# A four-layer graph network on one core: degree counts moved from the row expansion into two aggregation passes, expansion steps overlapped, x preloaded, second step tables made later

## The chip, the core and the metric

The kernel runs on one core of a Trainium2 chip. The metric is the device time of one execution in microseconds, the median of the runs; lower is better. The engines are PE (matrix products), DVE (vector), ACT (scalar), POOL (also the issuer of indirect DMAs) and SP (a queue that issues DMAs and waits).

## What is computed

6250 nodes with 256 features, 100000 edges (src, dst), the edges sorted by dst. Four layers follow each other, each behind a layer norm and a relu and each added to the residual x:

```python
edge_index = stack([src, dst])
h = relu(layernorm(x)); x = x + L0(h)   # h@W, then two hops of spmm with edge_weight: relu(w0*h1 + w1*h2 + h)
h = relu(layernorm(x)); x = x + L1(h)   # three GraphSAGE layers: h@W_self + (segment_sum(h[src], dst) * inv_deg)@W_neigh + bias
h = relu(layernorm(x)); x = x + L2(h)   # dinv[row]*dinv[col]-weighted segment_sum over row = src, @W + b, leaky
h = relu(layernorm(x)); x = x + L3(h)   # 16 relations, gated messages, segment_sum over dst
inv_deg = where(deg_dst > 0, 1/max(deg_dst, 1), 0);  dinv = where(deg_src > 0, 1/sqrt(max(deg_src, 1)), 0)
```

The degrees are counts: deg_dst of edges by dst, deg_src of edges by src. inv_deg is first used in the first GraphSAGE layer, dinv at the end of the third.

## The kernel before

**Tiling.** Nodes lie in 49 tiles of 128. Edges lie in 782 chunks of 128, one edge per partition; eight chunks are a chunk group (98 of them), and four groups fit into the tile `ring`, 32 slots of 256 features and some fields. A step is a pair of a chunk and a node tile that it touches; there are at most 831, run in 104 groups of eight (`GROUPS`, L31 and following). For each step the tables `tile_row`, `slot_row`, `need_row` and `free_row` say which tile, which slot, which chunk group must have arrived and when a slot is free. Table 0 is for the order by dst, table 1 for the order by src.

**Stages in order.** (1) Preparation, 0 to 191 us: the edges are loaded (`chunk_rows`), a counting sort by source tile ranks them (`mask`, `pick` on DVE, `body` on PE and ACT), and `find_steps(0)`, `find_steps(1)` (L932) make both step tables on DVE, one small operation after the other; PE turns them (L1390, L1394), SP writes them to DRAM and loads them as rows. (2) The input stage, 191 to 331 us: for each tile SP loads x into `nx` (L425, two buffers; a load waits for `norm` of two tiles before), DVE makes `stats`, `moments`, `rstd` and `norm`, ACT `std`, `relu` and the copies out of PSUM, PE turns the tile and multiplies it by the first layer's weight, and ACT puts the product into `acc` (`support`, L602). SP stores h to DRAM. (3) The row expansion, 331 to 1577 us (`expand`, L1113 on DVE and L1414 on PE): for every edge, in dst order, the row of its dst is made by a product of the turned one-hot with the tile in `acc`, scaled on ACT and scattered by POOL to the edge's place in src order, in `by_src`. (4) Seven passes of `sums(l)` (L1171 on DVE, L1459 on PE). Pass 0 reads the scattered rows in order; passes 1 to 6 gather their rows with one indirect DMA per chunk on POOL (`gathers`, L847). In each step PE multiplies the one-hot of the chunk (128 edges x 128 keys) by the chunk's rows, and DVE adds the product to its tile of `acc` or `keep`. Pass 1 is by src, pass 2 by dst. Between the passes there are stages over the 49 tiles (hop stage, SAGE1, SAGE2, SAGE3, conv).

**A step group of the expansion.** On DVE, in this order: `row_hot(g+1)` (one compare that makes eight one-hots, L1095 onehot), register loads, the copy of both halves of the turned one-hots out of PSUM (L1124), `count(g)`, four compares that make the digit one-hots of src and dst (`lo_hot`, `hi_hot`, both in `keep`), then eight adds into `ring` (L1135), each half behind PE's product. On PE: eight transposes (L1423), sixteen product instructions (L1433; an f32 product is two pairs of weight load and matmul), then sixteen small bf16 products (L1442) that add the counts of src and dst up in `degrees`. On ACT: `finish_rows` (eight scalings L658, a copy of the ranks L660) when the adds of a chunk group are done, then `clear_slots` (L648, L649) of the group three ahead, when the scatters of that slot have landed (`sorted_out`). On POOL: eight scatters per chunk group (L819), behind `rows_final`.

**What sets the order.** Each engine runs its own program in order, and waits are on semaphores written out by hand. The degrees are read out of PSUM behind the expansion (L1147, L1148), and `psem("degrees")` lets POOL copy the fields and SP load h into `keep`. The step tables of the source order must be in SBUF before anything of pass 0 starts.

## Time and profile before

| | |
|---|---|
| median of 3 runs | 9323.82 us (9323.41 to 9330.29) |
| the profiled execution's own time | 9329.61 us |
| its span | 9327.8 us |
| busy over the span | PE 5844.9 (63%), PEld 4265.4 (46%), DVE 5037.2 (54%), ACT 2185.0 (23%), POOL 5430.6 (58%) |
| granted TensorE clock, mean | 0.811 of 2.4 GHz |
| preparation; input stage | 191 us; 140 us |
| row expansion | 1246 us |
| pass 0; each of passes 1 to 6 | about 601 us; about 982 us |

PE is the time of matmuls, PEld that of weight loads, which partly overlap. A gap "issue" is one in which the engine waited for nothing that the profile shows. In the lists of instructions a line is: line of the kernel, engine, operation, out<-in, shape, count, busy us, mean ns of one, and the idle time of the engine before them with what ended most of it. Busy times of stages are given as us of each engine. The profiled execution is one run; its own time lies 5.8 us above the median.

### The profile page before, as it was taken

What the parts mean: (1) busy time and instruction counts of PE and PEld (TensorE: products, weight loads), DVE (VectorE), ACT (ScalarE), POOL (GpSimd) and SP (SyncE); (2) the same over time, 40 slices, a digit from 0 to 9 for tenths busy, and PEclk for the clock granted to TensorE, in tenths of its full rate; (3) what the DMA queues carried; (4) which work ended last, traced back from release to release, by engine and by line L of the source; (5) the groups of instructions that cost most, each with busy time, mean ns of one, the idle gap of its engine ahead of it and who ended that gap; (6) DMA issues with size and microseconds to landing.
All of it is one profiled execution on the core that took longest, in us unless ns stands there. A gap on an engine that the chain in (4) does not pass through costs nothing. (4 is left out here: it accounts for less than half of the span.)

```text
span 9327.8 us, 122876 instructions
## 1 busy us (share of the span) xinstructions
PE 5844.9 (63%) x21003; PEld 4265.4 (46%) x21004; DVE 5037.2 (54%) x10233; ACT 2185.0 (23%) x5885; POOL 5430.6 (58%) x5953
## 2 busy tenths in 40 slices
PE   6666665765666555556555566553556689976655
PEld 4444544553444444445444444442444444444444
DVE  7677776775444545554454445556444433334444
ACT  1444444332333410002000020001000034443332
POOL 0366665004777557775777757775777710027776
PEclk8777777998777788888887888886777799987777
DMA  1222223664333333333333333333333334333333
GB/s 37 79 86 86 86 82 120 189 191 137 105 105 105 115 119 105 105 105 100 105 105 105 106 98 105 105 105 111 104 105 105 105 128 136 135 123 105 105 105 116
DMA packets 570907, 1019.46 MB, mean 109 GB/s; under 512 B 107669, under 2 KB 395084, under 8 KB 570820
## 3 DMA queue, kind: packets, MB, share of 16 engines
q0 software_dynamic: 263648, 723.34, 25.8%
q1 hardware_dynamic: 295988, 288.31, 9.6%
q10 hardware_dynamic: 11184, 6.83, 0.3%
q8 instruction: 31, 0.51, 0.0%
q14 instruction: 56, 0.46, 0.0%
HBM read 757.50 MB, written 260.58 MB: 109 GB/s over the span
## 5 line engine op out<-in xcount | busy, mean ns | idle before, releaser
L1477 PE MATMUL ps_sum<-ring,onehot 128*128 x11648 | 3789.2, 493 | 2793.6 <-SPq L412 1361.7
L1477 PEld LDWEIGHTS ps_sum<-ring,onehot 128*128 128x128 f32 x11648 | 2876.3, 254 | 3706.0 <-issue 3148.4
L847 POOL DMA_INDIRECT ring<-table,stage x3920 | 3708.5, 946 | 1267.6 <-issue 1147.0
L1192 DVE TENSOR_TENSOR acc<-acc,ps_sum 128x256 f32 x4992 | 2098.3, 420 | 2623.8 <-PE ps_sum L1477 2011.3
L819 POOL DMA_INDIRECT by_src<-ring,stage x784 | 834.7, 1065 | 551.6 <-ACT stage L660 326.9
L1433 PE MATMUL ps_sum<-acc,keep 128*128 x1664 | 617.5, 551 | 473.7 <-DVE keep L1124 473.7
L847 POOL DMA_INDIRECT ring<-rel_table,stage x784 | 741.4, 946 | 281.2 <-issue 274.8
L1433 PEld LDWEIGHTS ps_sum<-acc,keep 128*128 128x128 f32 x1664 | 471.1, 290 | 603.3 <-issue 498.1
L631 ACT COPY stage<-D_idx 128x8 int32 (+1 forms) x294 | 57.2, 197 | 2826.0 <-PE ps_sum L1477 2824.5
L1379 PE MATMUL ps_sum<-ring,nhT 128*128 128x512 f32 x1568 | 711.1, 596 | 0.6
L862 POOL COPY acc<-zeros 128x256 f32 (+1 forms) x245 | 103.5, 423 | 1017.7 <-ACT nh L741 706.6
L1095 DVE TENSOR_TENSOR onehot<-ps_M,D_key 128x1024 f32<-128x1024 f32 x520 | 632.9, 1217 | 20.9 <-issue 20.2
L1192 DVE TENSOR_TENSOR keep<-keep,ps_sum 128x256 f32 x832 | 349.9, 421 | 528.2 <-PE ps_sum L1477 430.3
L658 ACT ACTIVATE ring<-ring,keep 128x256 f32<-128x256 f32 x784 | 323.4, 494 | 605.6 <-DVE ring L1135 605.6
L1135 DVE TENSOR_TENSOR ring<-ring,ps_sum 128x256 f32 x832 | 350.0, 421 | 179.1 <-PE ps_sum L1433 82.4
L1379 PEld LDWEIGHTS ps_sum<-ring,nhT 128*128 128x128 f32 x1568 | 287.2, 191 | 288.6 <-issue 271.3
L1095 DVE TENSOR_TENSOR onehot<-ps_M,early 128x1024 f32<-128x1024 f32 x312 | 380.7, 1221 | 50.3 <-ACT early L695 30.9
L1379 PE MATMUL ps_M<-W,nhT 128*128 128x256 f32 x1372 | 393.2, 412 | 4.5 <-issue 2.3
L617 ACT ACTIVATE ring<-ring,early 128x256 f32<-128x256 f32 x784 | 323.3, 494 | 231.9 <-DMA ring<-table,stage 230.7
L617 ACT ACTIVATE ring<-ring,D_w 128x256 f32<-128x256 f32 x784 | 323.3, 494 | 230.1 <-DMA ring<-rel_table,stage 229.5
L631 ACT COPY stage<-early 128x8 int32 (+1 forms) x196 | 38.1, 197 | 1391.0 <-PE ps_sum L1477 1362.9
L831 POOL CAST early<-ring 128x8 f32 (+1 forms) x98 | 18.7, 191 | 560.8 <-DMA ring<-by_src 560.8
(185 smaller groups left out, 3849.3 us busy)
## 6 DMA issues: line engine op xcount, KB each, us to landing
ring<-by_src SPq DMA_DIRECT2D x98, 1056.0 KB, 5.3
rel_table<-onehot SPq DMA_DIRECT2D x392, 256.0 KB, 2.1
ring<-table,stage POOLq DMA_INDIRECT x3920, 2.7
table<-nt SPq DMA_DIRECT2D x196, 128.0 KB, 1.7
by_src<-ring,stage POOLq DMA_INDIRECT x784, 2.4
ring<-rel_table,stage POOLq DMA_INDIRECT x784, 2.7
nx<-in_x_dram SPq DMA_DIRECT2D x96, 128.0 KB, 2.1
hD<-nh SPq DMA_DIRECT2D x49, 128.0 KB, 1.7
```

What stands on the lines that cost most here:

```text
L617: ins = nc.scalar.activation(ring[:, j, 0:D], ring[:, j, 0:D], ACT.Copy, scale=weight[:, ds(GROUP * LAP * i + j, 1)])
L631: nc.scalar.copy(stage[:, GROUP * k:GROUP * (k + 1)], table[:, ds(GROUP * LAP * i + GROUP * k, GROUP)]).then_inc(staged, 1)
L658: nc.scalar.activation(ring[:, slot, 0:D], ring[:, slot, 0:D], ACT.Copy, scale=record_row[:, ds(FIELDS * (at + j) + 2, 1)])
L819: nc.gpsimd.indirect_dma_start(out=by_src, out_offset=bass.IndirectOffsetOnAxis(ap=stage[:, slot:slot + 1], axis=0), in_=ring[:, slot, :], ...
L847: nc.gpsimd.indirect_dma_start(out=ring[:, slot, 0:D], out_offset=None, in_=table, in_offset=bass.IndirectOffsetOnAxis(ap=stage[:, slot:sl ...
L862: nc.gpsimd.tensor_copy(acc[:, ds(t, 1), :], wide(zeros)).then_inc(S.p.sem, 1)
L1095: return nc.vector.tensor_tensor(to, index.rearrange("p (o e) -> p o e", o=1).to_broadcast([P, GROUP, n]), values.rearrange("p (j o) -> p ...
L1135: nc.vector.tensor_tensor(a, a, ps_sum[:, j:j + 1, :], ALU.add).then_inc(row_added, 1)
L1192: nc.vector.tensor_tensor(a, a, ps_sum[:, j:j + 1, :], ALU.add).then_inc(added, 1)
L1379: ins = nc.tensor.matmul(to, h[:, k, :], w(k), start=(k == 0), stop=(k == 1))
L1433: ins = nc.tensor.matmul(ps_sum[:, HALF * h + j:HALF * h + j + 1, :], turned_hot[:, h, j * P:(j + 1) * P], acc[:, ds(t, 1), :], start=True ...
L1477: ins = nc.tensor.matmul(ps_sum[:, j:j + 1, :], onehot[:, GROUP * (k % 2) + j, :], ring[:, ds(slot, 1), 0:D], start=True, stop=True)
```

## The change

Degree counts no longer come from digit one-hots in the expansion. In passes 1 (by src) and 2 (by dst) PE multiplies each step's one-hot by a column of ones, once more per step, and adds the result into the column of the step's tile in `ps_h`. DVE copies the counts out behind each pass and makes `dinv` and `inv_deg` there. The expansion's order is changed on DVE and PE, so that half a group's turned copy and transposes stand between the halves of the group before. x is loaded in eight DMAs at the start into `acc`, where the input stage reads it. `find_steps(1)` and its tables are made in the middle of the expansion. Cut to its core:

```diff
@@ sync @@
+            sp.wait_ge(psem("x_clear"), 1)
+            for t in range(0, TILES, OUT_TILES):
+                whole = min(OUT_TILES, N // P - t)
+                sp.dma_start(acc[:, t:t + whole, :], x[t * P:(t + whole) * P, :].rearrange("(t p) d -> p t d", p=P)
+                             ).then_inc(x_in, 16)
+            sp.dma_start(acc[0:LAST_ROWS, TILES - 1, :], x[(TILES - 1) * P:N, :]).then_inc(x_in, 16)
             sp.wait_ge(others_in, 16 * 12)
...
-            walk_sp([("load", 3), ("store", 2)], dict(load=load_x, store=put_h))
+            step_tables(0)
+            walk_sp([("store", 2)], dict(store=put_h))
+            step_tables(1)
...
-            sp.wait_ge(psem("degrees"), 1)
+            sp.wait_ge(row_added, STEPS)
+            sp.wait_ge(rows_final, CHUNK_GROUPS)
@@ scalar @@
-            act.wait_ge(tile_in, 16 * 8)
+            act.wait_ge(tile_in, 16 * 4)
...
-            act.wait_ge(psem("deg"), 1)
-            nc.scalar.activation(dinv[:, :], dinv[:, :], ACT.Sqrt).then_inc(misc_act, 1)
+            act.wait_ge(tile_in, 16 * 8)
...
             stage_indices(S_idx, 1, S_w)
+            act.wait_ge(psem("deg"), 1)
+            nc.scalar.activation(dinv[:, :], dinv[:, :], ACT.Sqrt).then_inc(misc_act, 1)
@@ gpsimd @@
-            pool.wait_ge(psem("degrees"), 1)
+            pool.wait_ge(psem("rows_added"), 1)
@@ vector @@
-            find_steps(1)
             dve.wait_ge(gath, 16 * STEP_TILES)
...
-                        dve.wait_ge(S.load[b], 16 * i + 16)
...
+            dve.wait_ge(x_in, 16 * (TILES // OUT_TILES + 1))
...
-            low_digits(D_idx[:, 0:COLS], src_lo)
-            small(nc.vector.tensor_copy(dst_hi.bitcast(I32), record[:, :, 0]))
-            low_digits(dst_hi.bitcast(I32), dst_lo)
-            digits(dst_hi.bitcast(I32), dst_hi)
...
-            def expand(g, k):
+            def turned_copy(g, h):
+                dve.wait_ge(hots_turned, 2 * g + h + 1)
+                nc.vector.tensor_copy(turned_hot[:, h, :], hot_T[h][:, :]).then_inc(turned_out, 1)
+
+            def expand(g, k, later=2):
...
-                if not (isinstance(g, int) and g == GROUPS - 1):
-                    row_hot(g + 1, 1 - k)
...
-                for h in range(2):
-                    dve.wait_ge(hots_turned, 2 * g + h + 1)
-                    if not starts:
-                        dve.wait_ge(row_halves, 2 * (g - 1) + h + 1)
-                    nc.vector.tensor_copy(turned_hot[:, h, :], hot_T[h][:, :]).then_inc(turned_out, 1)
-                if not (isinstance(g, int) and g >= CHUNK_GROUPS):
-                    count(g)
                 dve.wait_ge(slots_ready, need)
                 for h in range(2):
                     dve.wait_ge(row_halves, 2 * g + h + 1)
...
                         nc.vector.tensor_tensor(a, a, ps_sum[:, j:j + 1, :], ALU.add).then_inc(row_added, 1)
+                    if later >= 1:
+                        turned_copy(g + 1, h)
+                if later >= 2:
+                    row_hot(g + 2, k)
...
+            for lo, hi in ((1, GROUPS // 4), (GROUPS // 4, GROUPS // 2 - 1)):
+                with dve.Fori(lo, hi) as i:
+                    for k in range(2):
+                        expand(2 * i + k, k)
+                if lo == 1:
+                    find_steps(1)
...
             dve.wait_ge(added, GROUP + 2 * STEPS)
+            small(nc.vector.tensor_copy(deg_src[:, :], degrees))
+            dve.sem_inc(psem("degrees"), 1)
+            small(nc.vector.tensor_scalar(dinv[:, :], deg_src[:, :], 1.0, None, ALU.max))
+            dve.sem_inc(psem("deg"), 1)
...
             dve.wait_ge(HOP.p.sem, HOP.p.at("clear", TILES - 1))
+            dve.wait_ge(misc_act, 2)
+            small(nc.vector.reciprocal(dinv[:, :], dinv[:, :]))
+            small(nc.vector.scalar_tensor_tensor(dinv[:, :], deg_src[:, :], 0.5, dinv[:, :], ALU.is_gt, ALU.mult))
             sums(2, D_key)
...
+                if l == 3:
+                    small(nc.vector.tensor_copy(dtmp[:, :], degrees))
+                    dve.sem_inc(psem("degrees"), 1)
...
@@ tensor @@
             def expand(g, k, more=True):
                 pe.load(row_tiles, tile_row[0][:, ds(GROUP * g, GROUP)])
                 for h in range(2):
                     pe.wait_ge(turned_out, 2 * g + h + 1)
...
                     ins.then_inc(row_halves, 1)
+                    if more:
+                        turn_hots(g + 1, 1 - k, h)
-                pe.wait_ge(hist_hots, g + 1)
-                for v in range(2):
-                    for j in range(GROUP):
-                        ins = nc.tensor.matmul(degrees[v], lo_hot[:, v, j, :], hi_hot[:, v, j, :], start=False, stop=False,
-                                               skip_group_check=True)
-                ins.then_inc(hist_used, 1)
...
             def sums(l):
+                if l in (1, 2):
+                    nc.tensor.matmul(ps_h[:, 0:P], zeros[:, 0:P], zeros[:, 0:P], start=True, stop=False,
+                                     skip_group_check=True).then_inc(psem("counts_clear"), 1)
...
+                        if l in (1, 2):
+                            pe.load(row_tiles, tile_row[n][:, ds(GROUP * g, GROUP)])
...
                             for j in range(h * HALF, (h + 1) * HALF):
+                                if l in (1, 2):
+                                    t = pe.snap(row_tiles[j], min_val=0, max_val=TILES - 1)
+                                    nc.tensor.matmul(degrees[:, ds(t, 1)], onehot[:, GROUP * (k % 2) + j, :], ones_f[:, :],
+                                                     start=False, stop=False, skip_group_check=True)
...
+                if l < 2:
+                    pe.wait_ge(psem("degrees"), l + 1)
```

## Rows read from the trace of the kernel before

**Rows 1.** Windows: us, busy of PE, PEld, DVE, ACT, POOL, clock, DMA, GB/s.

```profile
191.00:331.00 140.00, 91.84 (x296) 61.38 (x296) 61.66 (x205) 64.43 (x197) 0.00 (x0) 0.76 0.29 90
...
347.50:1577.00 1229.50, 743.94 (x4014) 601.10 (x4012) 920.54 (x1524) 517.52 (x1063) 834.66 (x784) 0.78 0.24 86
...
1589.00:2190.00 601.00, 422.41 (x1664) 306.29 (x1664) 463.85 (x937) 202.28 (x824) 31.07 (x192) 0.98 0.58 182
...
2209.00:3191.00 982.00, 585.08 (x1648) 445.03 (x1648) 461.69 (x922) 336.97 (x871) 741.47 (x784) 0.74 0.35 105
```

**Rows 2.** Waits of the expansion, 350 to 1560: total, times, longest.

```profile
ACT ring L658 <- DVE ring L1135: 591.5, 96, 15.3
...
POOL by_src L819 <- issue: 220.7, 690, 1.9
...
POOL by_src L819 <- ACT stage L660: 169.7, 80, 11.3
```

**Rows 3.** Timeline of an expansion step: start, us, engine, what, count, idle before.

```profile
902.00 0.60 PE L1423 MATMUL ps_h<-ident,onehot 128*128 128x128 f32 x4
...
903.77 3.30 ACT L658 ACTIVATE ring<-ring,keep 128x256 f32<-128x256 f32 x8 [5.31 <-DVE ring L1135]
...
905.31 0.97 POOL L819 DMA_INDIRECT by_src<-ring,stage  x1 [0.30 <-issue]
...
906.37 0.69 DVE L1124 COPY keep<-ps_T 128x512 f32<-128x512 f32 x1 [1.21 <-issue]
...
907.31 5.40 PE L1433 MATMUL ps_sum<-acc,keep 128*128 x16 [4.71 <-DVE keep L1124]
...
907.76 1.90 ACT L648 COPY ring<-zeros 128x2048 f32<-128x2048 f32 x1 [0.60 <-DMA by_src<-ring,stage]
...
907.98 1.65 POOL L819 DMA_INDIRECT by_src<-ring,stage  x1 [1.71 <-ACT stage L660]
...
911.13 4.36 DVE L1135 TENSOR_TENSOR ring<-ring,ps_sum 128x256 f32 x8 [0.26 <-PE ps_sum L1433]
```

**Rows 4.** Groups over the whole trace: busy us, mean ns, idle before.

```profile
L819 POOL DMA_INDIRECT by_src<-ring,stage x784 | 834.7, 1065 | 551.6 <-ACT stage L660 326.9 <-issue 224.7
...
L1095 DVE TENSOR_TENSOR onehot<-ps_M,D_key 128x1024 f32<-128x1024 f32 x520 | 632.9, 1217 | 20.9 <-issue 20.2 <-DVEq L78 0.3
...
L1095 DVE TENSOR_TENSOR keep<-iota,early 128x392 bf16<-128x392 f32 (+1 forms) x294 | 221.2, 780 | 0.0
...
L1095 DVE TENSOR_TENSOR keep<-iota,keep 128x1024 bf16<-128x1024 f32 x98 | 119.4, 1218 | 0.0
```

**Rows 5.** Timeline, first and last scatter.

```profile
347.53 1.03 POOL L819 DMA_INDIRECT by_src<-ring,stage  x1 [157.25 <-ACT stage L660]
...
1575.62 0.97 POOL L819 DMA_INDIRECT by_src<-ring,stage  x1 [0.30 <-issue]
```

**Rows 6.** Timeline of the preparation on DVE.

```profile
177.74 0.19 DVE L942 CAST keep<-keep 128x48 int32<-128x48 f32 x1
...
185.85 2.19 DVE L1017 TENSOR_SCALAR keep<-ring,keep 128x128 f32<-128x128 int32 x7
```

**Rows 7.** Input stage: the group of stats, and two lines of the timeline.

```profile
L1038 DVE BATCH_NORM_STATS2 st<-nx 128x6 f32<-128x256 f32 x49 | 20.9, 426 | 46.1 <-DMA nx<-in_x_dram 45.4 <-DVEq L78 0.6
...
251.01 0.16 DVE L1051 RECIPROCAL mv<-mv 128x1 f32<-128x1 f32 x1 [0.36 <-ACT mv L570]
...
252.85 0.16 DVE L1051 RECIPROCAL mv<-mv 128x1 f32<-128x1 f32 x1 [0.42 <-ACT mv L570]
```

**Rows 8.** Timeline of PE in pass 1 and 2; groups of the gate product.

```profile
2615.97 6.12 PE L1477 MATMUL ps_sum<-ring,onehot 128*128 x16 [4.00 <-ACT ring L617]
...
4307.66 1.99 PE L1477 MATMUL ps_sum<-ring,onehot 128*128 x8 [0.26 <-DVE acc L1192]
...
L1379 PEld LDWEIGHTS ps_M<-gw,nhT 128*128 128x128 f32 x196 | 29.9, 194 | 23.8 <-ACT onehot L768 11.5 <-issue 11.5 <-ACTq L78 0.9
...
L1379 PE MATMUL ps_M<-gw,nhT 128*128 128x16 f32 x196 | 25.7, 244 | 0.5 <-ACTq L78 0.5
```

More of the change, by code:

```diff
@@ L181, in gnn @@
         ones_b = sb("ones_b", [P, 1], BF16)
+        ones_f = sb("ones_f", [P, 1])
         zeros = sb("zeros", [P, D])
@@ L263, in gnn @@
         hot_T = [ps_T, ps_h]
-        degrees = [ps_M[:, 0, 64 * v:64 * v + TILES] for v in range(2)]
+        degrees = ps_h[:, 0:TILES]
         two_banks = [ps_sum[:, 4 * b:4 * b + 4, :].rearrange("p a b -> p (a b)") for b in range(2)]
@@ L419, in walk_sp @@
                 walk(sp, Steps(None, order), do)
-            def load_x(t, i, b):
-                n = rows_of(t)
-                if not first(t):
-                    sp.wait_ge(IN.v.sem, IN.v.at("norm", t - 2))
-                sp.dma_start(nx[b][0:n, :], node_rows(x, t, n)).then_inc(IN.load[b], 16)
             def put_h(t, i, b):
@@ L913, in digits @@
                 small(nc.vector.scalar_tensor_tensor(hi, places, float(E), hi, ALU.is_ge, ALU.add))
-                if lo is not None:
-                    low_digits(nodes, lo)
-            def low_digits(nodes, lo):
-                small(nc.vector.tensor_scalar(lo.bitcast(I32), nodes, P - 1, None, ALU.bitwise_and))
-                small(nc.vector.tensor_copy(lo, lo.bitcast(I32)))
             def cast(q):
@@ L1409, in _, with turn_hots, expand @@
             pe.wait_ge(IN.s.sem, IN.s.at("table", TILES - 1))
-            pe.wait_ge(tile_in, 16 * 8)
-            pe.wait_ge(psem("zeros"), 1)
-            nc.tensor.matmul(ps_M[:, 0, 0:P], zeros[:, 0:P], zeros[:, 0:P], start=True, stop=False,
-                             skip_group_check=True).then_inc(psem("hist_clear"), 1)
-            pe.wait_ge(psem("hist_clear"), 1)
-            def expand(g, k):
-                starts = isinstance(g, int) and g < 1
-                pe.wait_ge(row_hots, g + 1)
-                for h in range(2):
-                    if not starts:
-                        pe.wait_ge(turned_out, 2 * (g - 1) + h + 1)
-                    for j in range(HALF):
-                        ins = nc.tensor.transpose(hot_T[h][:, j * P:(j + 1) * P], onehot[:, GROUP * k + HALF * h + j, :],
-                                                  ident[:, :])
-                    ins.then_inc(hots_turned, 1)
+            pe.wait_ge(tile_in, 16 * 4)
+            def turn_hots(g, k, h):
+                pe.wait_ge(row_hots, g + 1)
+                for j in range(HALF):
+                    ins = nc.tensor.transpose(hot_T[h][:, j * P:(j + 1) * P], onehot[:, GROUP * k + HALF * h + j, :],
+                                              ident[:, :])
+                ins.then_inc(hots_turned, 1)
+            def expand(g, k, more=True):
                 pe.load(row_tiles, tile_row[0][:, ds(GROUP * g, GROUP)])
@@ L1428, in expand @@
                     pe.wait_ge(turned_out, 2 * g + h + 1)
-                    if not starts:
+                    if not (isinstance(g, int) and g < 1):
                         pe.wait_ge(row_added, GROUP * (g - 1) + HALF * (h + 1))
```

95 lines of the change are left out of this document (43 added, 52 removed).

## The prediction

> **What bounds the kernel now.** I read the windows of the stages first, then the waits of the expansion, then single instructions. The windows [rows 1] show that no engine is full anywhere in the stretches touched: the row expansion takes 1229.5 us with DVE at 921, POOL at 835 and PE at 744; pass 1 takes 982 us with POOL at 741 and PE at 585; the input stage takes 140 us with PE at 92. So each stage is bounded by a chain or by issue gaps, and the waits must say which. In the expansion POOL's waits [rows 2] are of two sorts: 220.7 us of issue gap, which belongs to each of its indirect DMAs, and 169.7 us for ACT's staged indices. ACT in turn waits 591.5 us for DVE's adds: DVE is the pacemaker. Over one step group its time adds up as: one-hot 1.22 us [rows 4], two copies of 0.69 and, the first, 1.21 us in which its sequencer loads registers, four counting compares in two pairs, and eight adds in 4.36 us [rows 3, 4]. The counting compares are 221.2 + 119.4 us over 98 groups, 3.5 us a group [rows 4]. Together 1.22 + 1.21 + 1.37 + 3.5 + 0.26 (the wait before the adds) + 4.36 = 11.9 us; the stage's 1229.5 us over 104 groups is 11.8. The sum closes, so this is one serial loop on DVE, with PE's sixteen product instructions (5.40 us [rows 3]) hidden behind the counting.
>
> **Expansion after the change.** DVE loses 3.5 us a group. New order: adds of half h of g, copy of half h of g+1, then the one-hot of g+2. PE now has product half 0, transposes of half 0 of g+1, product half 1, transposes of half 1. The DVE loop is 1.22 + 1.21 + 1.37 + 4.36 = 8.2 us if PE is never late. The tightest PE chain is one-hot ready, four transposes (0.60 us [rows 3]), product half 1 (half of 5.40, 2.7), first half 1 add: 3.3 us; in that time DVE has its register loads, half 0 adds and a copy, 1.21 + 2.18 + 0.69 = 4.1 us. So PE is in time, by 0.8 us. 104 groups are 849 us. That is less than POOL's own floor, so **POOL becomes the bound**. At the stage's end, without DVE beside them, its scatters take 0.97 us and 0.30 of issue gap, 1.27 us from start to start [rows 5]. The mean is 1.065 [rows 4] because those beside the counting compares, which read two tiles of SBUF, are longer (1.65 us in [rows 3]). With the compares gone I take 784 x 1.272 = 997 us. ACT between two groups has to wait for a scatter's landing (it clears from 907.76, 1.5 us after the last scatter of the group before ended at 906.28 [rows 3]), clear (1.9 + 0.2), scale eight chunks (3.3) and stage (0.18): 7.1 us against POOL's 10.2 us for a group, so it stays hidden, with 3 us to spare. The first scatter, at 347.5, I keep. The last one now ends at 1576.6 [rows 5]; after: 347.5 + 997 = 1344.5. **Gain 232 us.** The clearing of the accumulators on DVE then lies beside POOL's last groups.
>
> **Second step tables.** find_steps(1) leaves the serial preparation: from 177.74 to 185.85 DVE did nothing else [rows 6]. Its product is needed only at the source sort. The step-key subtraction behind it needs seven gathers that POOL issued before; should the last be in flight still, that takes a us of it back. **Gain 8.1 us.** Of its DMAs, one store and four row loads stand on SP's queue after the last store of h, with the sorted rows behind them, which wait for the end of the expansion anyway. In the middle of the expansion DVE is away for some 9 us once; PE's transpose waits behind it. By 8.2 against POOL's rate (10.2 x 98/104 = 9.6 us per step group) DVE is ahead by the ring's cleared slots, up to two groups, which covers it. Without that cover it costs 9 us.
>
> **Input stage.** stats waits 45.4 us in all for x, 1.8 us in every second tile [rows 7]. x now comes in eight DMAs, 6.4 MB: at the 90 GB/s that this whole stage drew [rows 1] that is 71 us, and the sort before it lasts over 150, so it is hidden. On SP's queue the eight issues stand ahead of the wait for the other edge rows and the dst copy, which are needed only after the sort. From the second tile of a pair the pace without load is known: reciprocals at 251.01 and 252.85 [rows 7], 1.84 us a tile. 49 x 1.84 = 90, and 5 us to fill: 95 against 138 (140 less the digit work). **Gain 43 us**; bounds 0 (all of PE's 92 us at 1.2 GHz: 92 x 0.76/0.5 = 140, the stage's length) and 45. I take the pace seen, since a PE that works more is granted more: pass 0 [rows 1]. The digit operations after the stage go too; the last table tiles lie over them, and I count nothing.
>
> **Counting on PE, passes 1 and 2.** Each step adds one product of the one-hot with a column of ones, and an f32 product is two instruction pairs: 16 pairs a group. No row shows this shape. Below: nothing, if they hide in the 4.00 us that PE waits in each group [rows 8]; no gain, since POOL, which sets the pass, is not touched. Above: weight load and matmul one behind the other, 0.194 + 0.244 us (the 16-column product [rows 8]), 7.0 us a group. The nearest rows are the transposes, also 128x128 f32 weights with a short stream: 0.60 us for four, 0.15 each, so 2.4 us a group; that is my value. PE's group is then 3.98 (2 x 1.99 at 2.4 GHz [rows 8]) + 2.4 + 0.5 (the gap of 0.26 before a half, twice) = 6.9 us. At pass 1's granted clock of 0.74, between 1.2 and 2.4 GHz, the sixteen took 6.12; 6.12 + 2.4 + 0.5 = 9.0. POOL allows 982/104 = 9.4. So both passes stay POOL's, and only the last burst behind the last gather grows: 3.5 us each, **7 us lost**. A PE that pauses less is also granted the fuller clock: where pass 0 left it gaps of (601 - 422)/104 = 1.7 us a group the row says 0.98 [rows 1]. Eight registers more per group are loaded on PE's sequencer in its wait. Between the passes two operations of the degree arithmetic now stand before the hop stage and four before the first aggregation stage. Six small ones at the 0.19 us of [rows 6], and a handover of the semaphore each time: **1.7 us lost**. One wait of DVE for the square root stands behind the hop stage, under ACT's last table tiles. ACT's square root waits behind them, before the hop stage's own; the extra wait queues nothing but that stage.
>
> Here the Trainium skill speaks against the change: TensorE: Matmul & The Clock Gate, Part 3 (row/col tiling, what overlaps), says that a weight load overlaps with matmuls in flight only when their row groups differ, and all loads here use the full array. By that rule a pair costs the sum of both. The trace disagrees for this kernel's wide products: eight pairs with loads of 0.19 and streams of 256 columns end in 1.99 us, 0.25 a pair. Whether the one-column form behaves so no row shows.
>
> **Sum.** -232 - 8.1 - 43 + 7 + 1.7 = -274.4 us against the profiled execution's own 9329.6 (span 9327.8): 9055. The median of the runs, 9323.8, is 5.8 below that: **9049 us**.
>
> **Rivals.**
> Weight loads don't hide (slower). In passes 1 and 2 a pair costs 0.438 us: 7.0 + 3.98 + 0.5 = 11.5 us a group, 1196 us a pass, 214 more than POOL's 982, twice: 9049 + 428 = 9477. It costs anything only from (9.4 - 4.5)/16 = 0.31 us a pair, and turns the sign at about 0.39 (137 us a pass, 1.3 us a group more). For it: the 16-column row, whose parts are that long. Against: transposes and wide products, both pipelined. Chance 0.07.
> PE at the lower clock. If the clock stays as low as now and the counts stretch with it (2.4 x 6.12/3.98 = 3.7), a group is 10.3 us: +91 us a pass at worst, 9231; half of that in one pass, 9095. For it: clock 0.74 in pass 1. Against: PE would then hardly pause. Chance 0.12.
> The steps don't overlap. If copy, products, second half of adds, one-hot and register loads still follow each other, a group is 0.69 + 5.4 + 2.18 + 1.22 + 1.21 = 10.7, 1113 us, 116 more than forecast: 9165. For it: PE's transposes wait for DVE's last operation of a group, in order ahead of product half 1. Against: the 0.8 us of slack above. Chance 0.11.
> That the counts are not removed from the expansion is not possible by the diff. The forecast has 0.70.
>
> **Range and chances.** A measurement of this kernel can tell about 0.2%, 19 us, from no change. The forecast's own bounds: input stage gain 0 to 45 (+43, -2), counts from nothing lost (-7) to a loss of 20 us (+13), step tables uncovered (+9), scatters 1.26 to 1.30 us each (-9, +22). Few of these meet: 9025 to 9105. Mild forms of the clock rival and a partly failing overlap take it to 9130. Faster holds all cases but the first rival, whose weaker form can end level: faster 0.90, same 0.03, slower 0.07.
>
> **What the profile would show.** Scatters at 0.97 + 0.30 throughout, POOL's wait for ACT's stage under 20 us, the expansion near 1015 us from first one-hot to last scatter: right. If that wait stays over 100 us, the overlap failed; PE's wait on DVE's copy tells where. In the input stage the wait for x must be gone and the reciprocals 1.8 us apart. In passes 1 and 2 the gathers must stay 1.25 us apart; if POOL waits for ACT's stage there and PE is over 95% busy, the counts are the bound and my sum is wrong by far more than all other terms.

## The result, and the profile after

The changed kernel takes **9272.88 us** (median of 5 runs, 9254.33 to 9279.92) against 9323.41 for the kernel before in the same rounds, a ratio of 0.9943 [0.9933, 0.9954]: 0.6% faster. The forecast was 9049, range 9025 to 9130. The sign was right, the size was not: 50 us came of a forecast 274. The profiled execution took 9279.92 us, its span is 9278.2 us, the mean granted clock 0.778 of 2.4 GHz (0.811 before).

Marks set in both traces say where it went. "Gain" is how much earlier the changed kernel is at that mark; the last column is the length of the part that ends there.

| mark, us | before | after | gain | part, before / after |
|---|---|---|---|---|
| first stats of the input stage | 191.61 | 183.95 | 7.7 | |
| copy of iota behind that stage | 331.27 | 275.69 | 55.6 | 139.7 / 91.7 |
| first scatter | 347.53 | 291.78 | 55.7 | |
| last scatter | 1575.62 | 1293.16 | 282.5 | 1228.1 / 1001.4 |
| first gather of pass 1 | 2209.22 | 1926.60 | 282.6 | |
| first stats of the hop stage | 3208.47 | 3142.64 | 65.8 | 999.3 / **1216.0** |
| first gather of pass 2 | 3326.03 | 3256.53 | 69.5 | |
| first operation of SAGE1 | 4317.85 | 4266.63 | 51.2 | 991.8 / 1010.1 |
| end (the run's own time) | 9329.61 | 9279.92 | 49.7 | |

Up to pass 1 the forecast comes out within a microsecond (232 + 8.1 + 43 = 283.1 against 282.6), in part by luck: the expansion gave 5.3 us less and the input stage 4.9 us more than forecast. Pass 1 then gives back 216.8 us and pass 2 18.3. The page's second section shows pass 1 at a glance: the clock digits of slices 10 to 13 (232 us each, so 2088 to 3015) are 5, the lower level, while PE's own are 8 and 9.

```profile
PE   6666656778989788887565565562555689975565
...
PEclk9988889965555677777888888886777799987777
```

The windows of input stage, expansion, pass 1 and pass 2, with the columns of [rows 1]:

```profile
183.00:276.00 93.00, 73.84 (x294) 45.22 (x294) 56.17 (x198) 63.95 (x196) 0.00 (x0) 0.94 0.21 69
...
291.78:1293.16 1001.38, 602.80 (x2444) 455.22 (x2442) 590.79 (x1159) 511.12 (x1065) 760.96 (x783) 0.85 0.29 106
...
1943.00:3155.00 1212.00, 1084.43 (x3354) 915.51 (x3354) 477.41 (x969) 343.70 (x896) 733.51 (x779) 0.50 0.28 85
...
3290.00:4200.00 910.00, 795.07 (x3263) 680.62 (x3263) 458.25 (x957) 17.98 (x91) 688.47 (x728) 0.72 0.36 105
```

The input stage runs at 0.94 where it had 0.76; the expansion takes 1001 us with POOL at 761 (784 x 0.97). In pass 1 PE is busy for 1084 us, where it had 585, at a clock of 0.50, that is at 1.2 GHz throughout. Two windows of 100 us within it, and then the timeline of PE for a step (L1471 is the one-column count, L1474 the wide product):

```profile
2500.00:2600.00 100.00, 96.12 (x301) 82.08 (x301) 42.36 (x85) 30.37 (x80) 63.84 (x68) 0.50 0.28 88
...
2900.00:3000.00 100.00, 98.73 (x309) 84.88 (x310) 42.33 (x84) 29.59 (x78) 66.64 (x71) 0.50 0.30 92
```

```profile
2511.23 0.42 PE L1471 MATMUL ps_h<-ones_f,onehot 128*128 128x1 f32 x2
...
2511.51 1.20 PE L1474 MATMUL ps_sum<-ring,onehot 128*128 x2
...
2512.51 0.42 PE L1471 MATMUL ps_h<-ones_f,onehot 128*128 128x1 f32 x2
```

From one count to the next are 1.28 us, 0.28 of them the count's two pairs and 1.00 the wide product's. A group is 10.2 us without a pause; with waits (PE has 30 of some 4 us in 1140 us) it is 1216 / 104 = 11.7 us, where POOL needs 9.4. So POOL now waits, and for whom, the waits of pass 1 (1990 to 3130) say:

```profile
ACT stage L630 <- PE ps_sum L1474: 786.5, 90, 11.9
...
POOL ring L847 <- issue: 228.0, 693, 1.9
...
POOL ring L847 <- ACT stage L630: 190.8, 42, 5.7
```

ACT, which sees to the next rows' indices, waits 786 us for PE's product; POOL waits 191 us for ACT: 42 times, some 4.5 us each. Beside POOL's issue gap, there in either kernel, that is nearly the whole loss of 217 us.

### The profile page after: what moved, and what is told of

It is laid out like the page before. It is cut to its first block and busy times, and to the rows that moved or that the text cites. A ratio compares the mean times of both kernels' runs of the same rounds, so it can differ in the third digit from the quotient of the medians.

```text
span 9278.2 us, 127367 instructions
## 1 busy us (share of the span) xinstructions
PE 6461.4 (70%) x22741; PEld 4859.1 (52%) x22766; DVE 4693.2 (51%) x9834; ACT 2175.6 (23%) x5885; POOL 5362.6 (58%) x5953
## 5 line engine op out<-in xcount | busy, mean ns | idle before, releaser
L1474 PE MATMUL ps_sum<-ring,onehot 128*128 x11648 | 4413.0, 526 | 1978.8 <-SPq L415 1092.1
L1474 PEld LDWEIGHTS ps_sum<-ring,onehot 128*128 128x128 f32 x11648 | 2812.1, 262 | 2623.5 <-issue 2242.6
L1471 PEld LDWEIGHTS ps_h<-ones_f,onehot 128*128 128x128 f32 x3328 | 982.6, 298 | 569.7 <-issue 336.9
L819 POOL DMA_INDIRECT by_src<-ring,stage x784 | 761.9, 972 | 349.6 <-issue 237.7
L1471 PE MATMUL ps_h<-ones_f,onehot 128*128 128x1 f32 x3328 | 656.0, 266 | 291.1 <-ACT ring L616 126.5
L1373 PE MATMUL ps_sum<-ring,nhT 128*128 128x512 f32 x1568 | 711.3, 596 | 0.6
L1420 PE MATMUL ps_sum<-acc,keep 128*128 x1664 | 505.8, 458 | 278.8 <-DVE keep L1098 277.8
L1420 PEld LDWEIGHTS ps_sum<-acc,keep 128*128 128x128 f32 x1664 | 358.7, 226 | 357.4 <-issue 303.4
L1373 PEld LDWEIGHTS ps_sum<-ring,nhT 128*128 128x128 f32 x1568 | 287.3, 191 | 288.7 <-issue 271.8
L1373 PE MATMUL ps_M<-W,nhT 128*128 128x256 f32 x1372 | 400.7, 418 | 5.2 <-PEq L78 0.3
```

The costliest lines, as they stand in the source:

```text
L819: nc.gpsimd.indirect_dma_start(out=by_src, out_offset=bass.IndirectOffsetOnAxis(ap=stage[:, slot:slot + 1], axis=0), in_=ring[:, slot, :], ...
L1373: ins = nc.tensor.matmul(to, h[:, k, :], w(k), start=(k == 0), stop=(k == 1))
L1420: ins = nc.tensor.matmul(ps_sum[:, HALF * h + j:HALF * h + j + 1, :], turned_hot[:, h, j * P:(j + 1) * P], acc[:, ds(t, 1), :], start=True ...
L1471: nc.tensor.matmul(degrees[:, ds(t, 1)], onehot[:, GROUP * (k % 2) + j, :], ones_f[:, :], start=False, stop=False, skip_group_check=True)
L1474: ins = nc.tensor.matmul(ps_sum[:, j:j + 1, :], onehot[:, GROUP * (k % 2) + j, :], ring[:, ds(slot, 1), 0:D], start=True, stop=True)
```

## The experiments

Three theories of pass 1: **Mix** (one-column products between wide ones keep the clock down, however busy PE is), **Start** (the pass begins at 1.2 GHz after PE's pause, PE is the bound there, and it never gets out) and **Cost** (the counts fill PE, in whatever order). Experiments 9 and 10 are about the expansion.

### 1. No counts in pass 1

```diff
-                                if l in (1, 2):
+                                if l == 2:
```

> The count products of pass 1 are left out (the source degrees come out as zero, and with them the third layer's sum); pass 2 keeps its own. All theories say that what they cost in pass 1 comes back: from the first gather of pass 1 to the first operation of the hop stage 1216.0 us goes back to about 999 (that of the kernel before), and the whole to 9273 - 217 = 9056 us. If the loss had come from another part (the later step tables, the source order's registers, the DMAs), the pass would stay long, over 1150 us.

Measured: 9065.22 us (9061.56 to 9072.01), ratio to before 0.9714 [0.9698, 0.973]; pass 1 took 999.7 us, mean clock of the span 0.815. The source counts alone are the loss. All that the change does up to pass 1 is kept.

### 2. The same counts in a block

Pass 1's sixteen count pairs of a group stand in a row ahead of the wait for its gathered rows, and the sixteen wide pairs then follow each other.

```diff
+                        if l in (1,):
+                            pe.wait_ge(hots, l * GROUPS + g + 1)
+                            for j in range(GROUP):
+                                t = pe.snap(row_tiles[j], min_val=0, max_val=TILES - 1)
+                                nc.tensor.matmul(degrees[:, ds(t, 1)], onehot[:, GROUP * (k % 2) + j, :], ones_f[:, :],
+                                                 start=False, stop=False, skip_group_check=True)
                         if l == 0:
                             pe.wait_ge(fields_out, 2 * need)
...
-                                if l in (1, 2):
+                                if l == 2:
```

> Pass 1 does all the same products, but the sixteen one-column pairs of a group stand in a block ahead of the wait for the arrival, and the wide products follow each other without them. Mix theory (a one-column product between wide ones keeps the clock at 1.2 GHz): the wide products come in bursts of 5.4 to 6.1 us as in the kernel before, the block takes 16 x 0.145 = 2.3 us at 1.2 GHz, a group some 8.5 to 9 us, under POOL's 9.4; granted clock over 0.6, pass 1 at 1000 to 1020 us, the whole at 9060 to 9080. Cost theory (the counts fill PE, in whatever order): 9273, clock 0.50. Start theory (a pass that begins at 1.2 GHz and is PE-bound there stays there): 9273 too, since it begins as before.

Measured: 9065.58 us (9062.67 to 9069.59), ratio 0.9713 [0.9697, 0.9729]; pass 1 took 998.95 us. The timeline of PE in it, and one window:

```profile
2503.73 5.36 PE L1480 MATMUL ps_sum<-ring,onehot 128*128 x16 [3.06 <-ACT ring L616]
...
2508.93 1.84 PE L1465 MATMUL ps_h<-ones_f,onehot 128*128 128x1 f32 x16
```

```profile
2500.00:2600.00 100.00, 74.80 (x337) 63.90 (x338) 47.85 (x96) 34.97 (x90) 75.63 (x81) 0.78 0.36 105
```

Sixteen count pairs take 1.84 us, then PE waits 3 us for the rows. The work is the changed kernel's, and it costs nothing: Cost falls. Over 1990 to 2900 the granted clock is 0.75 here, 0.75 with no counts at all (experiment 1), 0.74 before [rows 1]. So the block leaves the clock as it is without counts; with the counts one by one it is 0.50. But the block also stands ahead of a wait, so order and place are not yet apart.

### 3. A warm start that was none

> Twenty-four wide products into a free bank stand right before the first group of pass 1, so that it begins at 2.4 GHz; the rest is as in the changed kernel. Start theory: the steps of 0.66 us that pass 2 shows at 2.4 GHz hold from there on, pass 1 is POOL's again, 1000 us, the whole near 9065. Mix theory: the clock falls back in the first groups and stays at 0.50; pass 1 about 1210 us, the whole 9270 to 9280.

The added block hung on the group number being a constant, which in pass 1 it never is: all its groups are turns of a loop. So nothing was added but a wait for the weights ahead of the pass, and the run says nothing on Start. It is a second look at the changed kernel: 9262.55 us, pass 1 1200.8 us. One thing is worth reading in its windows:

```profile
2500.00:2600.00 100.00, 90.14 (x349) 76.93 (x348) 49.10 (x99) 34.82 (x90) 69.65 (x74) 0.65 0.34 97
...
2600.00:2700.00 100.00, 80.17 (x246) 66.25 (x245) 33.73 (x68) 24.17 (x63) 60.52 (x64) 0.50 0.29 85
```

For part of this stretch the stream is at 2.4 GHz, and then again at 1.2 in full: by PE's timeline it rises at 2514.9 and falls at 2545.8, 0.4 us behind a wait of 4.05 us. The state is sticky, not locked. The changed kernel's five runs spread over 26 us, 9254 to 9280, against 4 us for experiment 5's; such stretches may be the reason, which was not looked at run by run.

### 4. A wide product in place of each count

```diff
+                                if l == 1:
+                                    nc.tensor.matmul(ps_T[:, 0:D], onehot[:, GROUP * (k % 2) + j, :], W[1][:, 0, 1, :],
+                                                     start=True, stop=True)
-                                if l in (1, 2):
+                                if l == 2:
                                     t = pe.snap(row_tiles[j], min_val=0, max_val=TILES - 1)
...
```

> In pass 1 each one-column count product is replaced by a product of the same one-hot with 256 columns of a weight tile, into a free bank: the same number of instructions, same weight loads, far more columns (the source degrees are left out). Mix theory: all products are wide, the clock rises to 2.4 GHz, and a group takes 32 x 0.25 = 8.0 us and 0.5 of gaps, under 9.4: pass 1 at 1000 to 1040 us, clock over 0.85, the whole at 9060 to 9110, less than the changed kernel though PE does more. Cost theory and start theory: at 1.2 GHz 32 x 0.5 = 16 us a group, pass 1 about 1680 us, the whole near 9740.

Measured: 9136.48 us (one run), pass 1 1071.4 us. With 256 columns in place of one PE has more to stream, and the pass is 145 us shorter than the changed kernel's. PE's timeline and one window:

```profile
2499.66 0.59 PE L1472 MATMUL ps_T<-W,onehot 128*128 128x256 f32 x2
...
2500.10 0.59 PE L1479 MATMUL ps_sum<-ring,onehot 128*128 x2
```

```profile
2500.00:2600.00 100.00, 74.30 (x296) 61.20 (x295) 41.79 (x84) 31.20 (x80) 75.71 (x80) 0.90 0.36 105
```

At 2.4 GHz a step is 0.86 us. The clock over 1990 to 2900 is 0.89. Mix holds, though the pass is 31 us above its range of 1000 to 1040, and Cost falls again; the 72 us over 999 go with stretches at the lower level; POOL's waits for ACT are still 61 us. With wide products alone PE fills its waits and is granted *more*: the kind of work counts, not only how full PE is. PE's timeline has 46 falls to 1.2 GHz in this pass, each within 1.5 us behind a wait of 2.2 to 4.1 us, and each is over after at most 6.1 us.

### 5. Blocks in both passes

The block of experiment 2 with `if l in (1, 2)`, and no count left between the wide products.

> The changed kernel with the sixteen one-column pairs of a group in one block ahead of the arrival wait, in pass 1 and in pass 2. In the changed kernel pass 2 took 1010.1 us from its first gather to the next stage's first operation, against 991.8 before; pass 1 in blocks took 998.95. Mix theory (one-column products between wide ones hold the clock down): pass 2's 18 us were stretches at the lower clock and come back as pass 1's did, pass 2 about 992 to 997 us, and 9065.6 - 15 = 9050 us in all, range 9044 to 9060. Rival (what is left in pass 2 is the counts' own work, at whatever clock and in whatever order): pass 2 stays near 1010, 9066 us.

Measured: **9044.22 us** (5 runs, 9042.42 to 9046.49), ratio to before 0.9696 [0.9682, 0.9709]. Pass 1 took 997.6 us, pass 2 994.1 (1010.1 with the counts one by one). Pass 2's loss was of the same kind. This is the best version: 3.0% faster than the kernel before, and by the medians 229 us faster than the changed one (two rounds, in which the kernel before took 9327.96 and 9323.41). A window of pass 1 and nearly the whole of pass 2, and then POOL's wait for ACT's stage in pass 1 (1990 to 2900):

```profile
2500.00:2600.00 100.00, 79.11 (x346) 67.34 (x346) 47.31 (x95) 34.87 (x91) 75.64 (x81) 0.73 0.36 105
...
3100.00:4000.00 900.00, 687.78 (x3224) 590.02 (x3224) 454.37 (x949) 17.78 (x90) 680.68 (x720) 0.81 0.37 105
```

```profile
POOL ring L847 <- ACT stage L630: 4.9, 16, 0.3
```

That wait was 191 us in the changed kernel.

### 6. More work: a dense stretch once in two groups

```diff
+                        if l == 1 and k % 2:
+                            for _ in range(4):
+                                nc.tensor.matmul(ps_T[:, 0:D], W[1][:, 0, 0, 0:P], W[1][:, 0, 1, :],
+                                                 start=True, stop=True)
```

> The changed kernel with its interleaved counts, and in pass 1 four wide f32 products (256 columns, eight pairs) more in a row once in every two groups: what pass 2 has from its own products. PE has more to do. Mix theory: a dense stretch now and then lifts the clock and it is held for the steps that follow; at 2.4 GHz a group is 5.24 + 1.0 + 0.5 = 6.8 us, under POOL's 9.4, and pass 1 comes down from 1216 us to near 1000 to 1080 us; 9060 to 9140 us in all. Cost theory (the lower clock is only what a busy PE gets here, work adds up): the added pairs take 0.49 us each at 1.2 GHz, 8 x 0.49 / 2 = 2.0 us a group, pass 1 goes up to some 1400 us, 9460 us. In between (the clock rises only while the dense pairs run): they cost 1.0 us a group, pass 1 near 1320 us, 9380 us.

Measured: 9147.11 us (one run), pass 1 1086.6 us: 129 us *less* than the changed kernel's pass, with 416 wide pairs more and the counts still one by one. PE's timeline shows the turn itself (L1477 is the count, L1480 the wide product, L1469 the dense stretch):

```profile
2519.57 1.20 PE L1480 MATMUL ps_sum<-ring,onehot 128*128 x2
...
2520.56 2.40 PE L1469 MATMUL ps_T<-W 128*128 128x256 f32 x8
...
2522.94 0.68 PE L1480 MATMUL ps_sum<-ring,onehot 128*128 x2
...
2539.39 3.78 PE L1469 MATMUL ps_T<-W 128*128 128x256 f32 x8 [4.20 <-ACT ring L616]
...
2545.65 0.68 PE L1480 MATMUL ps_sum<-ring,onehot 128*128 x2
```

A stream at 1.2 GHz (1.20 us a wide product) runs into eight wide pairs in a row and comes out at 2.4 GHz (0.68), and stays there for two groups. The next dense stretch, behind a wait of 4.2 us, is at 1.2 GHz, and 2.5 us after its end the wide product is at 0.68 again. So the clock toggles, and the pass is between: 7 us above the upper end of Mix's range.

### 7. A warm start that was one

48 wide products in a row, outside the loop, ahead of the whole pass (a wait for the weights stands before them, as in experiments 4 and 6).

```diff
+                if l == 1:
+                    pe.wait_ge(arrived, 1)
+                    for _ in range(48):
+                        nc.tensor.matmul(ps_T[:, 0:D], W[1][:, 0, 0, 0:P], W[1][:, 0, 1, :], start=True, stop=True)
```

> The changed kernel with 48 wide f32 products in a row (96 pairs, 24 us at 2.4 GHz, 47 us at 1.2) ahead of the whole of pass 1, once the first rows have arrived; this time they stand outside the loop, so that they run. Start theory (pass 1 begins at 1.2 GHz after PE's pause of 40 us, is bounded by PE there and never gets out): it now begins at 2.4 GHz, a group is 6.8 us, PE stays ahead of POOL, pass 1 near 1000 to 1020 us, 9060 to 9080 us. Mix theory: the clock goes up during the block (granted 1.0 in its last microseconds) and falls back to 0.50 within the first groups that alternate; pass 1 stays at 1200 us or gains the block's 24 to 47 us, 9255 to 9330 us.

Measured: 9276.08 us (one run), pass 1 1215.8 us, as if the block weren't there. A pass that begins at 2.4 GHz does not stay there, so Start, as it was put, falls. PE's timeline and three windows show how:

```profile
1940.48 23.05 PE L1455 MATMUL ps_T<-W 128*128 128x256 f32 x96 [39.62 <-ACT ring L616]
...
1963.51 0.68 PE L1480 MATMUL ps_sum<-ring,onehot 128*128 x2
...
1987.64 0.38 PE L1477 MATMUL ps_h<-ones_f,onehot 128*128 128x1 f32 x2 [1.41 <-DVE keep L1172]
...
1987.88 0.68 PE L1480 MATMUL ps_sum<-ring,onehot 128*128 x2
...
1989.29 1.20 PE L1480 MATMUL ps_sum<-ring,onehot 128*128 x2
```

```profile
1950.00:1955.00 5.00, 5.00 (x25) 4.41 (x24) 0.00 (x0) 0.46 (x2) 3.78 (x5) 1.00 0.35 104
...
1990.00:1999.00 9.00, 9.00 (x30) 7.74 (x29) 3.24 (x9) 3.50 (x9) 6.87 (x8) 0.50 0.35 102
...
2040.00:2060.00 20.00, 16.41 (x50) 13.53 (x50) 9.00 (x18) 6.92 (x18) 15.13 (x17) 0.50 0.35 105
```

The block (L1455) brings the clock to 1.00. The alternating stream begins at 2.4 GHz and holds it for some 26 us, so the one-column products do not push the clock down by themselves. At 1989.3, 1.65 us behind a wait of 1.41 us, the wide product goes from 0.68 to 1.20 us. It is back from 1999.4 to 2006.0, where it falls again, 0.9 us behind a wait of 1.71 us; behind 2006 it is at 0.68 only once more, from 2289.6 to 2297.2.

What a fall and a rise follow can be counted in the changed kernel's pass 2, where the clock goes up and down. A fall and the next rise, and one window of its pass 1:

```profile
3420.00 0.58 PE L1471 MATMUL ps_h<-ones_f,onehot 128*128 128x1 f32 x2 [3.73 <-SPq L415]
...
3440.64 1.91 PE L1373 MATMUL ps_M<-W,nhT 128*128 128x256 f32 x4
...
3443.39 0.68 PE L1474 MATMUL ps_sum<-ring,onehot 128*128 x2
```

```profile
2720.50:2853.50 133.00, 133.00 (x415) 113.79 (x415) 55.96 (x112) 38.03 (x99) 88.22 (x94) 0.50 0.30 93
```

In pass 2 the wide product goes from 0.68 to 1.20 us 33 times, each time within 1.9 us behind a wait of PE of 1.46 to 3.73 us (six waits of 2.5 to 2.6 us are followed by no fall). It comes back 33 times, 32 of them 1.3 to 3.3 us after the start of four wide pairs in a row (L1373), which pass 2 has once for each tile. Pass 1 has waits but no such stretch: for 133 us PE works without one wait and stays at 1.2 GHz. So falls follow waits, and what the counts one by one take away is the rise. That corrects Mix as well: they hardly ever let the clock rise, and do not lower it. It is read from where falls and rises stand; no run took the waits away.

### 8. Four counts, then four wide products

```diff
+                            if l in (1, 2):
+                                for j in range(h * HALF, (h + 1) * HALF):
+                                    t = pe.snap(row_tiles[j], min_val=0, max_val=TILES - 1)
+                                    nc.tensor.matmul(degrees[:, ds(t, 1)], onehot[:, GROUP * (k % 2) + j, :], ones_f[:, :],
+                                                     start=False, stop=False, skip_group_check=True)
                             for j in range(h * HALF, (h + 1) * HALF):
-                                if l in (1, 2):
...
                                 slot = pe.snap(slots_r[j], min_val=0, max_val=LAP * GROUP - 1)
```

> The changed kernel with the counts of a half in a row and then its four wide products (eight one-column pairs, eight wide pairs), in passes 1 and 2: the same work, no wait moved, twice as coarse a mix as one by one and half as coarse as the block. At 1.2 GHz it is again 10.24 us of products a group. If strict alternation is what holds the clock down, dense stretches of eight pairs free it: pass 1 near 1000 us, 9050 to 9070 us. If the share of one-column work is what counts, in blocks this small too, pass 1 stays near 1200 us, 9250 to 9280 us, and the block of sixteen was freed by its place ahead of the arrival wait, not by its order. A result between says that the grain sets the share of time at the higher clock.

Measured: 9134.4 us (one run), pass 1 1084.5 us, pass 2 998.0. No wait is moved, only the order within a half: 131 us of the pass's 217 come back. Order alone does it: one by one the clock is 0.50, in eights 0.71 to 0.80 by windows of 100 us. Over 1990 to 2900 it is 0.75, as with the block of sixteen, whose pass is yet 86 us shorter. That block also stands ahead of the arrival wait, so how much of the 86 us is grain and how much is place was not separated. The two levels stand beside each other in PE's timeline:

```profile
2502.67 3.65 PE L1475 MATMUL ps_sum<-ring,onehot 128*128 x8
...
2506.16 0.95 PE L1471 MATMUL ps_h<-ones_f,onehot 128*128 128x1 f32 x8
...
2506.97 1.97 PE L1475 MATMUL ps_sum<-ring,onehot 128*128 x8
```

### 9. One compare that reads two tiles of SBUF

The expansion's one-hot compares with `iota` in SBUF, not with its copy in PSUM.

> The changed kernel, but the one-hot of the row expansion compares with iota in SBUF, not with its copy in PSUM: one compare of 1.22 us a group that reads two tiles of SBUF. Theory of the prediction (POOL's scatters are longer beside DVE operations that read two SBUF tiles): before, 3.5 us of such compares a group went with a scatter of 1065 ns in the mean against 972 ns now, so 93 x 8 / 3.5 = 0.21 us for each us of compare; 1.22 us make 0.26 us a group, 32 ns a scatter, mean near 1004 ns, and since POOL sets the stage, all of it shows: 1001.4 us from first to last scatter become 1026, and the kernel 9280 to 9310 us in all. Rival (the scatters got shorter for another reason, fewer collisions with DMA traffic or less of ACT's work beside them): mean stays 972 ns, stage 1001 us, 9255 to 9280 us.

Measured: 9360.78 us (one run); the stage from first to last scatter takes 1082.2 us, not 1001.4. The timeline of DVE and POOL, and the group of the scatters:

```profile
700.28 1.21 DVE L1088 TENSOR_TENSOR onehot<-iota,D_key 128x1024 f32<-128x1024 f32 x1
...
700.44 1.89 POOL L819 DMA_INDIRECT by_src<-ring,stage  x1 [0.30 <-issue]
...
702.63 0.97 POOL L819 DMA_INDIRECT by_src<-ring,stage  x1 [0.30 <-issue]
```

```profile
L819 POOL DMA_INDIRECT by_src<-ring,stage x784 | 843.9, 1076 | 348.1 <-issue 237.5 <-ACT stage L659 110.6
```

The scatter beside the compare takes 1.89 us, not 0.97, and ends 0.84 us after the compare does, as if it began its work only when the compare was through. 86 of the 784 scatters take 1.54 to 2.01 us; in the changed kernel none takes over 1.02. The mechanism of the prediction is right, my price was a third of it: 81 us over 98 groups is 0.83 us a group for 1.22 us of compare. I had divided what was seen before by 3.5 us of compares a group; there POOL waited 170 us for ACT as well [rows 2], and part of the compares may have lain in its waits, which was not counted. The Trainium skill (Trainium Architecture — The Big Picture, What this means for kernel authors) calls the port pair of DVE and GpSimd an exclusive lock, not a split of bandwidth; the trace agrees, one scatter is longer by 0.9 us and its neighbours (0.97) by nothing.

### 10. No overlap in the expansion

```diff
             def expand(g, k, later=2):
+                if later >= 1:
+                    row_hot(g + 1, 1 - k)
...
+                for h in range(2):
+                    turned_copy(g, h)
                 dve.wait_ge(slots_ready, need)
...
-                    if later >= 1:
-                        turned_copy(g + 1, h)
-                if later >= 2:
-                    row_hot(g + 2, k)
...
```

> The changed kernel without the overlap of the expansion's steps: DVE makes the next group's one-hot, then both copies of this group's turned one-hots, then the eight adds, as before the change, but with no counting beside it. The third rival of the prediction gave such a loop 0.69 + 5.4 + 2.18 + 1.22 + 1.21 = 10.7 us a group, 1113 us from first to last scatter, against 1001.4 us with the overlap: 9390 us in all if that sum is right. If the counting compares alone were what held the stage, POOL's 10.2 us a group still set it: 1001 to 1010 us, 9260 to 9285 us, and the overlap gave nothing.

Measured: 9518.87 us (one run); first to last scatter 1245.4 us. Waits of 360 to 1200, and a step on DVE and PE:

```profile
ACT ring L657 <- DVE ring L1117: 461.7, 66, 24.4
...
PE ps_sum L1417 <- DVE keep L1098: 356.2, 70, 5.5
...
DVE ring L1117 <- PE ps_sum L1417: 290.8, 114, 3.6
```

```profile
707.05 0.69 DVE L1098 COPY keep<-ps_T 128x512 f32<-128x512 f32 x1 [1.05 <-issue]
...
708.01 3.62 PE L1417 MATMUL ps_sum<-acc,keep 128*128 x8 [5.28 <-DVE keep L1098]
...
711.89 4.36 DVE L1117 TENSOR_TENSOR ring<-ring,ps_sum 128x256 f32 x8 [3.55 <-PE ps_sum L1417]
```

The counting compares are gone and every scatter takes 0.97 us, and yet the stage is 17 us *longer* than before the change (1228.1). Some 9 us of these are `find_steps(1)`, which now stands in the stage (DVE from 895.5 to 904.4) and before stood ahead of it; the rest of the loop gained nothing. PE waits 5.3 us for the copies, its first half then takes 3.62 us, DVE waits 3.55 us for it, and ACT for DVE's adds. From these copies to the next (718.24) are 11.2 us, and the stage over 104 groups is 12.0. So with the compares gone the overlap is worth 244 us (the 9 us of find_steps that it hides included), more than the whole gain of 227; removing the compares alone is worth nothing. The reverse, the overlap with the compares still there, was not run. PE keeps the changed order here, with the next transposes between its halves, so this is not quite the order before the change. The rival's sum, 1113 us, was 132 too low: 10.7 us a group for what takes 11.2 where nothing else is late, and nothing for the other 0.8: find_steps, and groups such as the next (718.24 to 730.94), in which PE's second half is late as well.

## Why the prediction was right and wrong

**What bounds the kernel.** Right. The expansion was DVE's loop, with PE hidden behind the counting, and experiment 10 shows how close PE's chain lay beneath it.

**Expansion, 232 forecast, 226.7 measured.** Right, in its mechanism too. The group of the scatters, and a step of DVE, PE and ACT:

```profile
L819 POOL DMA_INDIRECT by_src<-ring,stage x784 | 761.9, 972 | 349.6 <-issue 237.7 <-ACT stage L659 111.9
```

```profile
907.63 1.90 ACT L647 COPY ring<-zeros 128x2048 f32<-128x2048 f32 x1 [4.92 <-DMA by_src<-ring,stage]
...
910.05 2.11 DVE L1113 TENSOR_TENSOR ring<-ring,ps_sum 128x256 f32 x4 [3.84 <-ACT ring L648]
...
912.08 0.68 DVE L1098 COPY keep<-ps_T 128x512 f32<-128x512 f32 x1
...
913.01 3.25 PE L1420 MATMUL ps_sum<-acc,keep 128*128 x8 [3.71 <-DVE keep L1098]
```

784 scatters of 972 ns with 0.30 of gap are the 997 us of the sum, and of POOL's 111.9 us of waiting for ACT's stage 109.15 stand before the first scatter, so under 3 us are left (169.7 before [rows 2]). At 907.63 ACT clears slots 4.92 us after it was ready, because it waits for scatters to land; DVE's adds (910.05) wait for ACT; DVE's copy follows them at once. The bound is POOL, and DVE's wait of 3.84 us for ACT is the slack of its own chain. find_steps(1) in the middle (766.9 to 775.9 on DVE) cost under 1 us: the longest gap of POOL behind it is 1.07 us. Experiment 9 bears out the reason given for the shorter scatters, at three times the price.

**Step tables, 8.1 forecast, 7.7 measured. Input stage, 43 forecast, 47.9 measured.** Right; the reciprocals stand 1.64 us apart (269.63, 271.28), not 1.84. "A PE that works more is granted more" held here: 0.94 for 0.76.

**Degree arithmetic.** About right: 0.6 us ahead of the hop stage (3140.01 to 3140.57) and 1.65 ahead of SAGE1 (4264.94 to 4266.59), 2.2 in all where 1.7 was forecast. It is in the parts' lengths above.

**Counting, +7 forecast, +235 measured.** This is the step that failed, at one term of it: "At pass 1's granted clock of 0.74, between 1.2 and 2.4 GHz, the sixteen took 6.12; 6.12 + 2.4 + 0.5 = 9.0", and the sentence behind it, "A PE that pauses less is also granted the fuller clock". From them followed "both passes stay POOL's"; pass 1 became PE's. The price of a count pair was even too high: 0.15 us taken, 1.84 / 16 = 0.12 measured in a block, 0.14 (0.28 / 2) within the stream at 1.2 GHz. What was missed is that the wide products would stretch: 8.0 us a group at 1.2 GHz against 6.12. A PE with some 30 waits in the whole pass, and none for 133 us, was granted 0.50 for 1200 us. The sentence had been drawn from pass 0, whose products are all wide, and carried over to a stream whose every second product has one column.

**The rivals.** The weight loads hide: sixteen count pairs take 1.84 us, where that rival had 7.0. The rule of the Trainium skill (TensorE: Matmul & The Clock Gate, Part 3) that a load overlaps only where row groups differ is contradicted for the one-column form too, since all these loads use the full array. The same part also says that a load may be pulled ahead into a background weight buffer, which would fit what is seen. "PE at the lower clock" is what came: 10.3 us a group it said, 10.2 it is. It had the chance 0.12 and the price +91 us, since it counted none of the waits around a group: in pass 1 that is 11.7. Its counter, "PE would then hardly pause", was true and did not help: few waits are enough for the clock to fall, and the stream between them did not lift it. The third rival did not come to pass, but experiment 10 shows that it would have been costlier than it said: 244 us (some 9 of them find_steps), not 116.

The same page, Part 1, says that the lower clock is the state of rest and that activity releases it. Experiments 4 and 6 agree as far as they go: more wide products, more clock; and the falls behind waits agree. But the changed kernel's pass 1, for 133 us busy without a wait at 0.50, is no state of rest, and there the trace disagrees.

**The range.** It reached to "mild forms of the clock rival" and stopped at 9130. The full rival in one pass with its waits would have been 9049 + 217 = 9266, which is within 7 us of where the kernel came out. What the prediction named as the sign of failure, POOL waiting for ACT's stage with PE over 95% busy, is what the trace shows. The forecast's own number, 9049, is near that of the version in blocks, 9044.22, partly by luck: the expansion's miss of 5.3 us and the input stage's of 4.9 cancel, and against the kernel before in its own round (9327.96) that version gains 284 us, not 274. With blocks the counts cost 0.6 us in the two passes (997.6 and 994.1 against 999.3 and 991.8), not 7.

**Open.** Why the alternating stream is granted the lower level is not settled. The runs show that the order of the same instructions decides, that the falls stand behind waits and nearly all rises behind wide products in a row; they do not show what in it the chip looks at, nor why four rises (three in experiments 3 and 7, one in pass 2) came with no such stretch. Pass 2's own four wide pairs in a row per tile go with its 0.72; pass 2 without them was not tried.

## What to carry to other kernels

A sum of PE's work is only as good as the clock it is made at: make it at both levels, and where it fits at the upper one alone, ask what keeps the engine there. Where PE has waits, keep some wide products in a row behind them, so that the clock can rise again: put short products in a block, ahead of a wait that is there anyway, and not one by one between wide ones. And when an engine is freed of filler work, look whether the filler hid a chain: here the removal gained nothing without the reordering.

## What the runs showed of the hardware that was not expected

- A stream without a wait for 133 us at 1.2 GHz: 1-column and 256-column f32 products in turn, clock 0.50. More work on the same engine shortened the pass: 416 wide pairs more, 129 us less.
- The same stream holds 2.4 GHz once it has it, for 26 us in experiment 7. All 33 falls to 1.2 GHz in the changed kernel's pass 2 stand within 1.9 us behind a wait of 1.46 to 3.73 us, 32 of 33 rises behind four wide pairs in a row.
- Sixteen one-column f32 pairs with full 128x128 loads take 1.84 us in a row, 0.12 us a pair (experiment 2).
- One DVE compare of 1.22 us with two SBUF inputs lengthens one scatter on POOL by 0.9 us, 81 us over 98 groups of eight (experiment 9).
